# Shorter routing steps, a reordered attention start, and far mixer lags summed on TensorE

## The edit

It has three parts. In the routing, two of the four small GpSimd steps of the layer norm go to VectorE, and in the first stage the 8 scatters of a batch are split, 4 ahead of the power steps and 4 behind. In the grouped attention, the copies of the first two batches out of PSUM go from VectorE to ScalarE, and the statistics of batch 2 stand later. In the tail, the lags of 5 and more (batches 5, 6 and 7) are matrix products of `vT` with diagonal matrices, summed in the two banks of the projections; VectorE takes the sum in with the lag of 4. ScalarE builds the 6 diagonals at the start of the tail, behind a Gelu that loads the table. The last two projections of a batch and its Silus stand first in their slot, not last.

```diff
@@ -386,12 +386,15 @@
             for n in range(3, B):
                 power(n)
             for n in range(2, STEP_COUNT):
+                scatters = 2 * T if 0 <= n - 4 < route.full else 0
+                if scatters:
+                    route.number(pool, n - 4)
+                for i in range(scatters // 2):
+                    route.scatter(pool, n - 4, i)
                 if routed(n - 2):
                     route.power(pool, n - 2)
-                if 0 <= n - 4 < route.full:
-                    route.number(pool, n - 4)
-                    for i in range(2 * T):
-                        route.scatter(pool, n - 4, i)
+                for i in range(scatters // 2, scatters):
+                    route.scatter(pool, n - 4, i)
 
         @block.scalar
         def _(act):
@@ -638,6 +641,7 @@
         self.bn = st.sb("bn", [P, T, 6], F32)
         self.mv = st.sb("mv", [P, T, 2], F32)
         self.tmp = st.sb("tmp", [P, T], F32)
+        self.minus_mean = st.sb("minus_mean", [P, T], F32)
         self.minus_half = st.sb("minus_half", [P, T], F32)
         self.rstd = st.sb("rstd", [P, T], F32)
         self.shift = st.sb("shift", [P, T], F32)
@@ -657,8 +661,8 @@
         self.target = st.sb("target", [P, depth, 2, T], U32)
         self.fill = st.sb("fill", [P, E + idle, ROW], F32)
         self.set_up = st.counter("set_up", 5)
-        self.stats_done = st.counter("stats_done", 2)
-        self.powered = st.counter("power_steps", 4)
+        self.stats_done = st.counter("stats_done", 3)
+        self.powered = st.counter("power_steps", 2)
         self.normed = st.counter("normed")
         self.copied = st.counter("row_copied")
         self.turned = st.counter("turned")
@@ -736,18 +740,17 @@
         for j in range(T):
             ins = dve.bn_aggr(self.mv[:, j, :], self.bn[:, j, :])
         ins.then_inc(self.stats_done.sem, 1)
+        dve.wait_ge(self.stats_done.sem, self.stats_done.at(m, 2))
+        dve.tensor_scalar(self.tmp[:, :], self.mv[:, :, 1], 1e-5, None, ALU.add)
+        dve.tensor_scalar(self.minus_mean[:, :], self.mv[:, :, 0], -1.0, None, ALU.mult).then_inc(self.stats_done.sem, 1)
 
     def power(self, pool, m):
         pool.wait_ge(self.stats_done.sem, self.stats_done.at(m))
         if m > 0:
             pool.wait_ge(self.normed.sem, self.normed.at(m - 1))
-        pool.tensor_scalar(self.tmp[:, :], self.mv[:, :, 1], 1e-5, None, ALU.add).then_inc(self.powered.sem, 1)
+        pool.tensor_tensor(self.rstd[:, :], self.tmp[:, :], self.minus_half[:, :], ALU.pow).then_inc(self.powered.sem, 1)
         pool.wait_ge(self.powered.sem, self.powered.at(m, 1))
-        pool.tensor_tensor(self.rstd[:, :], self.tmp[:, :], self.minus_half[:, :], ALU.pow).then_inc(self.powered.sem, 1)
-        pool.wait_ge(self.powered.sem, self.powered.at(m, 2))
-        pool.tensor_scalar(self.tmp[:, :], self.mv[:, :, 0], -1.0, None, ALU.mult).then_inc(self.powered.sem, 1)
-        pool.wait_ge(self.powered.sem, self.powered.at(m, 3))
-        pool.tensor_tensor(self.shift[:, :], self.tmp[:, :], self.rstd[:, :], ALU.mult).then_inc(self.powered.sem, 1)
+        pool.tensor_tensor(self.shift[:, :], self.minus_mean[:, :], self.rstd[:, :], ALU.mult).then_inc(self.powered.sem, 1)
 
     def apply(self, act, m):
         act.wait_ge(self.powered.sem, self.powered.at(m))
@@ -1438,6 +1441,13 @@
                 need(act, qkv_ready, qkv_ready.at(m - 1))
                 act.activation(xT[:, :], misc[0], ACT.Copy).then_inc(xT_ready.sem, 1)
 
+            def copy_qkv(m):
+                act.wait_ge(qkv_ready.sem, qkv_ready.at(m))
+                act.wait_ge(powered.sem, powered.at(m))
+                for j in range(T):
+                    ins = act.activation(qkv[:, m % 2, j, :], ps_qkv[:, j, 0:QKV], ACT.Copy, scale=factor[:, m % 2, j:j + 1])
+                ins.then_inc(qkv_copied.sem, 1)
+
             def drain(m, half):
                 act.wait_ge(pv_done.sem, pv_done.at(m, 2 * half + 2))
                 need(act, sums_turned, sums_turned.at(m - 1))
@@ -1461,6 +1471,9 @@
 
             act.dma_start(ident16[:, :], io["ident16"].bitcast(FP16)).then_inc(band_loaded.sem, 16)
             act.dma_start(band[:, :], io["band"].bitcast(BF16)).then_inc(band_loaded.sem, 16)
+            for m in range(2):
+                copy_xT(m)
+                copy_qkv(m)
             for m in range(UNITS2):
                 for c in range(plan(m).chunks):
                     exponent(m, c)
@@ -1636,12 +1649,11 @@
                     dve.wait_ge(back_added.sem, back_added.at(n, 1))
                 dve.tensor_tensor(x, flat(k.back[:, s, n * T:(n + 1) * T, :]), x, ALU.add).then_inc(back_added.sem, 1)
 
-            def stats(m, half_added=False):
+            def stats(m, halves_added=0):
                 p = m % 2
                 if m < B:
-                    if not half_added:
-                        add_back(m, 0)
-                    add_back(m, 1)
+                    for s in range(halves_added, 2):
+                        add_back(m, s)
                     dve.wait_ge(back_added.sem, back_added.at(m))
                 if m >= B:
                     dve.wait_ge(added.sem, added.at(m - B))
@@ -1777,16 +1789,14 @@
             stats(0)
             apply(0)
             stats(1)
-            copy_xT(0)
+            add_back(2, 0)
+            add_back(2, 1)
             apply(1)
-            stats(2)
-            copy_qkv(0)
             even_half(0)
-            copy_xT(1)
             squares(0)
             roots(0)
             units(0)
-            copy_qkv(1)
+            stats(2, halves_added=2)
             low_parts(0)
             stack(0)
             apply(2)
@@ -1804,7 +1814,7 @@
                     add_back(m + 3, 0)
                 copy_xT(m + 2)
                 if m > 0:
-                    stats(m + 3, half_added=m < B - 3)
+                    stats(m + 3, halves_added=int(m < B - 3))
                 copy_qkv(m + 2)
                 even_half(m + 2)
                 squares(m + 2)
@@ -2584,6 +2594,7 @@
 def tail(nc, k, out):
 
     BLOCKS = 3
+    FAR_LAG = 5
     Y = 3
     FFN = [(0, 0, 0), (0, 0, 1), (0, 0, 2), (0, 0, 3), (0, 0, 4), (0, 1, 0), (0, 1, 1), (0, 1, 2), (0, 1, 3), (0, 1, 4),
            (0, 2, 0), (0, 0, 5), (0, 2, 1), (0, 0, 6), (0, 2, 2), (0, 0, 7), (0, 1, 5), (0, 2, 3), (0, 1, 6), (0, 2, 4),
@@ -2627,6 +2638,7 @@
         ps_x, ps_y, ps_z, ps_h, ps_uv = bank[0], bank[1:4], bank[4], bank[5], bank[6:8]
         h = st.sb("h", [P, B, S], F32)
         entry = st.sb("entry", [P, 2, T, P], F32)
+        table = st.sb("table", [P, 1], F32)
         z = st.sb("z", [P, 2, T, P], F32)
         yT = st.sb("yT", [P, 2, S], F32)
         bn = st.sb("bn", [P, T, 6], F32)
@@ -2656,6 +2668,7 @@
         uT = st.sb("uT", [P, 2, FEAT, S], F32)
         mixed = st.sb("mixed", [P, 2, FEAT, S], F32)
         gated = st.sb("gated", [P, 2, FEAT, S], F32)
+        diagonal = st.sb("diagonal", [P, FEAT, B - FAR_LAG, P], F32)
 
         consts_set = st.counter("consts_set")
         x_stats = st.counter("x_stats", 2)
@@ -2679,9 +2692,14 @@
         uv_ready = st.counter("uv_ready", 2 * FEAT)
         silu_ready = st.counter("silu_ready", 2 * FEAT)
         taps = [st.counter(f"taps{c}") for c in range(FEAT)]
+        diagonals_set = st.counter("diagonals_set")
+        far_ready = st.counter("far_lags_ready", FEAT)
         gated_ready = st.counter("gated_ready", FEAT)
         stored = st.counter("stored")
         block = st.block(drain_pool=False)
+
+        def first_tap(n):
+            return sum(min(m, FAR_LAG - 1) + 1 for m in range(n)) + 1
 
         def tokens(b):
             return k.x[:, b * T:(b + 1) * T, :].rearrange("p a b -> p (a b)")
@@ -2773,6 +2791,12 @@
                                          scale=xrstd[:, e % 2, j:j + 1])
                 ins.then_inc(x_normed.sem, 1)
 
+            act.activation(table[:, :], k.beta[:, 0:1], ACT.Gelu)
+            for c in range(FEAT):
+                for i in range(B - FAR_LAG):
+                    at = c * B + FAR_LAG + i
+                    ins = act.activation(diagonal[:, c, i, :], k.ident, ACT.Copy, scale=k.coef[:, at:at + 1])
+            ins.then_inc(diagonals_set.sem, 1)
             in_order = sorted(entry_no, key=entry_no.get)
 
             def copy_in(f, b):
@@ -2822,6 +2846,8 @@
                     act.activation(to, ps_uv[c % 2], ACT.Silu, bias=k.buv[:, c:c + 1]).then_inc(silu_ready.sem, 1)
 
             for t in range(FIRST, END):
+                if t - 5 in mixes:
+                    silu(mixes[t - 5])
                 if unit_at(t - 1):
                     scale(unit_no[FFN[t - 1]])
                 if t + 2 in enters:
@@ -2836,8 +2862,6 @@
                     apply_mix(mixes[t - 2])
                 if t - 1 in mixes:
                     norm_mix(mixes[t - 1])
-                if t - 5 in mixes:
-                    silu(mixes[t - 5])
 
         @block.tensor
         def _(pe):
@@ -2896,7 +2920,18 @@
```

(32 more changed lines are left out.)

## The computation

```python
x = x + linear_attention(layernorm(x))
x = x + experts_top2(layernorm(x))        # routed, 8 experts
x = x + softmax_attention(layernorm(x))
x = x + experts_top2(layernorm(x))
x = x + grouped_attention(x)              # global latent, then local window of 32
x = x + ffn3(x)                           # 3 blocks: linear, layernorm, gelu, linear
x = x + mixer(x)
x = x + ffn3(x)

def mixer(x):                             # axis 0 of x is the batch, 8 long
    xn = x / (rms(x) + 1e-8)
    u = silu(xn @ Wu.T + bu)              # 256 features
    v = silu(xn @ Wv.T + bv)
    o[n] = sum over lag from 0 to n of coef[lag] * v[n - lag]
    return (u * o) @ Wo.T + bo
```

## Baseline

| what | before |
|---|---|
| median of 3 runs | 1538.23 us |
| profiled execution, its own time | 1539.63 us |
| span of the profile | 1537.9 us |
| mean granted TensorE clock | 0.925 |
| busy PE / PEld / VectorE / ScalarE / GpSimd | 1293.9 / 839.3 / 1027.8 / 828.6 / 853.4 us |
| the tail runs | from about 1264 us to the end |
| tail, 1440 to 1455 us: PE / VectorE / ScalarE / GpSimd busy of 15 us | 10.41 / 14.89 / 12.91 / 11.11, granted clock 0.84 |
| tail, 1455 to 1470 us: the same | 12.72 / 14.62 / 8.69 / 6.73, granted clock 0.90 |
| tail, 1395 to 1410 us: the same | 9.08 / 6.13 / 9.64 / 8.58, granted clock 0.66 |
| first exponential of the grouped attention starts | 867.13 us |
| table load of ScalarE ahead of the first Gelu, on the chain that ended last | 1.28 us at 1285.78 us |

### Profiler output for the unedited kernel

One profiled execution on the slowest core, in us unless ns is written; L12 is line 12 of the kernel. 1 busy time (PEld: TensorE's weight loads), 2 busy tenths in 40 slices (PEclk: granted clock), 3 DMA queues, 4 the chain that ended last, 5 costly groups with the idle time before them and its releaser, 6 DMA issues. The chain is left out here.

```text
span 1537.9 us, 33713 instructions
## 1 busy us (share of the span) xinstructions
PE 1293.9 (84%) x11257; PEld 839.3 (55%) x11257; DVE 1027.8 (67%) x3052; ACT 828.6 (54%) x1414; POOL 853.4 (55%) x1286
## 2 busy tenths in 40 slices
PE   5785899887899999878996588999999978876778
PEld 4665899732344444348995233444555546644556
DVE  5765555477889888735554778978666525756986
ACT  3642223213677777842331267878455546777675
POOL 4376655444346656655655678878434204666553
PEclk9976999998999999989998599999999987987899
DMA  8012222374323333232324000000000000000001
GB/s 246 13 40 69 80 68 71 78 155 110 78 77 81 91 90 91 76 98 76 84 70 122 24 1 1 2 1 2 2 1 2 2 1 1 1 1 1 1 1 56
DMA packets 86438, 79.42 MB, mean 52 GB/s; under 512 B 11791, under 2 KB 76175, under 8 KB 85968
## 3 DMA queue, kind: packets, MB, share of 16 engines
q1 hardware_dynamic: 72434, 55.07, 14.4%
q0 software_dynamic: 8640, 17.84, 3.5%
q10 hardware_dynamic: 5196, 4.35, 1.2%
HBM read 45.94 MB, written 31.28 MB: 50 GB/s over the span
## 5 line engine op out<-in xcount | busy, mean ns | idle before, releaser
L1459 ACT ACTIVATE grp_pt<-ps 128x1024 f32<-128x1024 f32 (+2 forms) x320 | 243.8, 800 | 171.3 <-PE ps L1538 89.8
L2487 DVE TENSOR_REDUCE soft_mx<-ps 128x2 f32<-128x1024 f32 (+3 forms) x256 | 199.2, 818 | 37.1 <-PE ps L2273 36.5
L2148 ACT ACTIVATE arena<-ps 128x768 f32<-128x768 f32 (+1 forms) x192 | 167.3, 881 | 82.1 <-PE ps L2306 69.9
L1039 POOL DMA_INDIRECT products<-moe_product,moe_rows_in x142 | 138.3, 974 | 125.0 <-DVE moe_product L1141 112.3
L1058 ACT ACTIVATE moe_hid<-ps 128x512 f32<-128x512 f32 x142 | 84.8, 597 | 204.0 <-PE ps L1089 202.4
L1089 PE MATMUL ps<-moe_rT,moe_W_now 128*128 128x128 f32 x1136 | 156.3, 282 | 11.7 <-DVE moe_rT L1133 6.6
L2049 POOL TENSOR_SCALAR_AFFINE_SELECT arena<-arena 128x256 f32<-128x256 f32 (+1 forms) x192 | 92.8, 487 | 119.6 <-ACT arena L2148 117.9
L1089 PEld LDWEIGHTS ps<-moe_rT,moe_W_now 128*128 128x128 f32 x1136 | 143.2, 198 | 14.7 <-DVE moe_rT L1133 7.2
L858 POOL DMA_INDIRECT sorted_rows<-route_row,route_target x128 | 127.7, 998 | 34.0 <-issue 30.2
L1558 PE MATMUL ps<-grp_pt,grp_vpad 128*32 128x160 f32 (+4 forms) x2048 | 138.4, 378 | 2.9 <-POOL grp_pt L1400 2.9
L1400 POOL TENSOR_SCALAR_AFFINE_SELECT grp_pt<-grp_pt 128x256 f32<-128x256 f32 (+1 forms) x192 | 112.1, 597 | 34.3 <-ACT grp_pt L1459 32.9
(11 more groups left out here) (372 smaller groups left out, 2859.6 us busy)
## 6 DMA issues: line engine op xcount, KB each, us to landing
moe_rows_in<-sorted_rows SPq DMA_DIRECT2D x142, 65.0 KB, 1.9
route_stacks<-soft_scratch_k SPq DMA_DIRECT2D x32, 192.0 KB
arena<-products SPq DMA_DIRECT2D x8, 512.0 KB, 7.6
soft_scratch_q<-soft_parts SPq DMA_DIRECT2D x16, 192.0 KB, 2.8
route_stacks<-soft_scratch_q SPq DMA_DIRECT2D x32, 96.0 KB
arena<-products SPq DMA_DIRECT2D x4, 768.0 KB, 12.4
soft_scratch_k<-soft_parts SPq DMA_DIRECT2D x15, 192.0 KB, 2.8
products<-moe_product,moe_rows_in POOLq DMA_INDIRECT x142, 2.3
```

The source lines that it names most:

```text
L1039: pool.indirect_dma_start(k.products, bass.IndirectOffsetOnAxis(rows_in[:, s % RING, DEST_COL:DEST_COL + 1].bitcast(U32), 0), product[:, s ...
L1459: act.activation(at.pair(pt[:, s % 2, :], pair, seg)[:, :, 0:w], ring[(chunks_before(m) + c) % 2][:, :, 0:w], ACT.Exp, scale=scale).then_i ...
L2148: act.activation(LATENT.pair(pt[:, s % 2, :], pair, seg)[:, :, 0:w], ring[second_turn(n, c) % RING3][:, :, 0:w], ACT.Exp, scale=scale).the ...
L2487: ins = dve.tensor_reduce(mx[:, tile, half, :, r], ring[first_turn(n, d) % RING3][:, :, at:at + keys], AX.X, ALU.max)
```

## Expected

It took GpSimd as the bound in the first stage, VectorE's serial chain at the grouped attention's start, and a full VectorE in the tail. Savings of 5 + 3 + 3 + 1 = 12 us gave 1526 us, range 1516 to 1537 us.

## On the chip

Change in run time: +1.7%.

The kernel after takes 1563.80 us (median of 10 runs, 1558.14 to 1572.86); the kernel before takes 1537.57 us beside it (10 runs). The ratio is 1.017, 95% interval 1.0145 to 1.0195: the change makes the kernel slower by 26 us.

What follows compares the result with a forecast made beforehand.

Steps and rivals of the forecast that it cites:

- The net of the far lags, 3 us less: Tail: 7.8 us of lag work off VectorE against 8.5 us of products onto TensorE, counted as 3 us less net.
- more tightly tied to VectorE: Tail: TensorE's slots would depend more closely on VectorE; no separate size was given, only the net of 3 us less.
- VectorE is full between about 1436 and 1475 us: Tail: VectorE has no free time in this stretch and loses 3.2 + 4.6 = 7.8 us of lags.
- The 12 products on TensorE, 8.5 us or more: Tail: TensorE gains 12 products of 711 ns or more, 8.5 us, where it was 70 to 85% busy.
- The named way to the slower side: Tail: products and Silus placed first stall feed-forward units about 2 us per mixer slot, 16 us, giving 1543 us; no own chance.
- The other half of that sentence: Tail: the 12 products, together with the Silus, stall the feed-forward units; 16 us for both over 8 batches.
- The routing, 5 us: First stage, GpSimd: some 3 us from two steps taken away, 2 us from 4 scatters put first; 5 us less.
- the grouped start, 3 us: Start of grouped attention: copies leave VectorE's serial chain, so the first exponential comes about 3 us sooner, and that stays.
- The early Gelu table, 1 us: Tail: loading the Gelu table earlier saves about 1 us.

## Afterwards

### Why the prediction was wrong

The prediction said 1526 us, 12 us less than before; the kernel takes 1563.8 us, 26 us more.

- **The main cause: the far sum became a wait for the engine that it was to relieve.** VectorE got rid of 7.4 us of work on the lags and stood idle 36.0 us ahead of the six instructions that take the sums out of the banks, up to 15.99 us at one. Its instructions run in order, and the sum was made last in TensorE's slot, behind other products that wait for ScalarE. With the far lags back on VectorE and all the rest of the change kept, the kernel took 1534.6 us, so the far lags cost 29 us. With the same products moved only to the start of TensorE's slot, it took 1546.9 us: 17 of the 29 us are the place in the order.
- **The net of the far lags, 3 us less, with TensorE's slots "more tightly tied to VectorE".** This is the step that failed, by its sign. The tail grew from 269.7 to 298.0 us, and the far lags cost 29 us. I had named the tie and given it no price: I subtracted work from work (7.8 us off VectorE, 8.5 us onto TensorE) in a stretch where a new wait in each direction decides. The first direction is VectorE's wait above. The second is TensorE's wait for a tap: it is coded with a number that VectorE reaches only a slot later than needed. With the exact number alone the kernel took 1552.9 us instead of 1563.8 us, and with both the exact number and the products first in their slot it took 1541.9 us. Most of the 7 us that are still left above 1534.6 us stays open; the 6 products of batch 7 took 7.56 us there at a granted clock of 0.71, against 5.32 us at 1.00 in the kernel after.
- **VectorE is full between about 1436 and 1475 us, so less work there is worth something.** The reading was right (38.34 of these 39 us busy), and the removed work measured 7.4 us against 7.8 us. But VectorE was full because it had lags of its own to add while it would otherwise wait. The removed lags were work that needed no engine's fresh result; in their place came one instruction that does.
- **The 12 products on TensorE, 8.5 us or more.** They took 10.8 us, on a path that had grown serial: with lags 6 and 7 left out, half of the products, the tail was 5.0 us shorter. I took the mean of one trace entry of a projection (711 ns) for a whole product. Each product has two entries, which overlap in part (24 entries of 592 ns for 12 products, 0.90 us busy for one). By the projections of the kernel before, 64 entries and 37.2 us for 32 products, it would have been 1.16 us each and 14 us in all.
- **The named way to the slower side: the Silus placed first stall the units by 16 us.** It was the wrong mechanism. With the far lags on VectorE, putting the Silus and the last projections last again took the kernel from 1534.6 to 1529.0 us, and its tail from 269.0 to 265.5 us. That order costs some 4 to 6 us, not the 29 us. (16 us on top of the forecast of 1526 us are 1542 us, not the 1543 us given.) The other half of that sentence, the products stalling the units, was closer, but more by where they stand than by how long they take.
- **The routing, 5 us, and the grouped start, 3 us.** Both mechanisms held; one was sized too high and the other too low. The first scatter starts 6.8 us earlier, and the experts' first product is sent 3.9 us earlier (1.6 to 4.9 us in the seven profiles of changed kernels). When the grouped attention begins, only 1.3 us of that lead are there; in the seven profiles it ranges from 3.0 us of lead to 6.6 us of delay, and I did not find out why. The stretch up to the first exponential of the grouped attention is 3.4 us shorter, 3.4 to 3.6 us in all seven. The whole way from the start of the grouped attention to the tail is 5.3 us shorter, and 5.3 to 6.7 us in the seven, so this part brings more than its start shows.
- **The early Gelu table, 1 us.** Sized too low. With the far lags on VectorE and the Silus last again, the early load is the only edit left in the tail, and the tail took 265.5 us against 269.7 us before, 4.2 us less (one profile each). The statistics of the sixth entry of the tail start 38.5 us after the tail begins before the change and 34.1 us after it, a lead of 4.4 us; see the last section.
- **The sum of these smaller parts.** They were forecast at 5 + 3 + 1 = 9 us, and the kernel with all but the far lags and the Silus' new order took 1529.0 us against 1538.5 us before (ratio 0.9955, 0.9933 to 0.9976), 9.5 us less. That the sum fits is in part luck: in its profile 1.2 us lie ahead of the grouped attention, 6.0 us between its start and the tail, and 4.2 us in the tail. The lag products turned this gain into a loss.

### What to carry to other kernels

Before work is moved off a full engine, look at whether it needed a fresh result of another engine; if not, it was also the filler between waits, and one instruction that takes in a foreign result can cost more than all that it replaces. Put the producer of such a result ahead of whatever in its own list waits for others: the same 12 products cost 17 us less at the start of their slot than at its end. And when a semaphore counts steps that run in an interleaved order, compute the number by walking through that order, since a sum over finished batches is safe and a slot too late.

### What the runs showed of the hardware

The first Gelu of the tail. In the kernel before, the table load of 1.28 us stands between the first units and their second product, and TensorE is idle 2.91 us ahead of that product, which then takes 2.08 us. In the kernel after, with the table loaded at the start of the tail, the idle time is 1.51 us and the product takes 1.13 us (timelines of TensorE, before and then after).

```profile
1287.91 2.08 PE L2879 MATMUL ps<-tail_yT,lin 128*128 128x512 f32 x2 [2.91 <-ACT tail_yT L2792]
```

```profile
1279.89 1.13 PE L2903 MATMUL ps<-tail_yT,lin 128*128 128x512 f32 x2 [1.51 <-ACT tail_yT L2816]
```

The granted clock is 0.50 over the product of 2.08 us and 1.00 over that of 1.13 us:

```profile
1287.91:1289.99 2.08, 2.08 (x4) 0.94 (x5) 0.00 (x0) 0.98 (x4) 0.00 (x0) 0.50 0.00 0
```

```profile
1279.89:1281.02 1.13, 1.13 (x4) 0.60 (x5) 0.00 (x0) 0.98 (x4) 0.43 (x1) 1.00 0.00 0
```

These are TensorE's two clock levels, 1.2 and 2.4 GHz. The Trainium skill, page "TensorE: Matmul & The Clock Gate", section "Part 1: The HAM clock gate", says that the gate lets only one of two levels through, by how busy the engine has lately been. The trace agrees with the two levels here. The early load of 1.28 us was worth more than its own length: with it as the only edit in the tail, the tail was 4.2 us shorter (265.5 against 269.7 us, one profile each), and in all seven profiles with the early load the statistics of the sixth entry come 4.4 to 6.2 us sooner in the tail. That the clock is what multiplies it is an argument; no run held the clock still.

The same shows in the far lags. Over 1395 to 1495 us the granted clock is 0.83 in the kernel after, and 0.91 with the far lags on VectorE, as well as with the products first in their slot and the exact tap number together. It is not the whole account, since the kernel before has 0.85 there and a tail 28.3 us shorter. The idle stretches of TensorE came with slower products: the first two projections of batch 7 took 3.66 us in the kernel after (granted clock 0.53), and 1.96 us with the products first in the slot (granted clock 1.00).
